# TensorE's order in two slots: the cross attention's scores and sums of values in front of the attention's values

## What was changed

Two numbers of TensorE's order change. `scores2` goes from 8.5 to 6.9 and `values2` from 8.5 to 6.95, so that each stands in front of its slot's attention values (7 and 7.1) and no longer behind them. No instruction is added or removed, and the other engines' orders are as they were.

```diff
                     2: [(3.5, lambda: turned(g1_ln, LN * c + 4, x1, g2_turn)), (4.5, lambda: queries2(c)),
-                        (8.5, lambda: scores2(c, b))],
-                    3: [(5.7, lambda: turn_p2(c)), (8.5, lambda: values2(c, b))],
+                        (6.9, lambda: scores2(c, b))],
+                    3: [(5.7, lambda: turn_p2(c)), (6.95, lambda: values2(c, b))],
```

## The program it belongs to

```python
x = layernorm(x + sparse_attention(x))          # top 64 scores of a causal row
x = layernorm(x + cross_attention(x, ctx))
x = layernorm(x + experts(x))

# cross attention
q = split(x @ wq.T + bq); k = split(ctx @ wk.T + bk); v = split(ctx @ wv.T + bv)
attn = softmax(einsum('bhqd,bhkd->bhqk', q, k) / 4)
out = einsum('bhqk,bhkd->bhqd', attn, v) @ wo.T + bo
```

## The kernel as it stood

| what | value |
|---|---|
| median of 3 runs | 1670.14 us |
| the profiled execution, its span | 1658.44 us, 1656.6 us |
| TensorE (PE) busy | 1269.5 us (77%) |
| VectorE (DVE) busy | 1352.0 us (82%) |
| ScalarE (ACT) busy | 1169.5 us (71%) |
| GpSimd (POOL) busy | 918.6 us (55%) |
| mean granted TensorE clock | 0.837 of full speed |

### One profiled run, no edit

How to read it: one execution, slowest core, us unless ns; L and a number is a source line. 1 busy time by engine, 2 the same in 40 slices (tenths; PEclk the granted TensorE clock), 3 DMA queues, 4 the chain that set the end, 5 groups by cost and what they waited for, 6 DMA issues and landing times. The chain is left out here.

```text
span 1656.6 us, 26324 instructions
## 1 busy us (share of the span) xinstructions
PE 1269.5 (77%) x6475; PEld 995.7 (60%) x6475; DVE 1352.0 (82%) x3197; ACT 1169.5 (71%) x3186; POOL 918.6 (55%) x1492
## 2 busy tenths in 40 slices
PE   5378887785889787776688888786688889776587
PEld 2256675564767575564666666465576767565465
DVE  7689989988788999988878899999868585989811
ACT  1287787885879787885687777786687887887321
POOL 4547785543748675643547675653455565444323
PEclk8588897887899998786698899687698999798588
DMA  7000000000000000000000000000000000000000
GB/s 222 0 5 4 18 1 20 1 1 26 2 24 1 24 1 20 1 1 13 14 8 18 8 17 8 14 1 7 14 1 21 7 15 8 14 1 4 14 4 17
DMA packets 21858, 24.66 MB, mean 15 GB/s; under 512 B 3881, under 2 KB 19266, under 8 KB 21698
## 3 DMA queue, kind: packets, MB, share of 16 engines
q1 hardware_dynamic: 18128, 20.66, 4.0%
q10 hardware_dynamic: 3570, 2.24, 0.5%
HBM read 20.73 MB, written 2.17 MB: 14 GB/s over the span
## 5 line engine op out<-in xcount | busy, mean ns | idle before, releaser
L1018 PE MATMUL psPU<-w_o,w_q 128*128 128x240 f32 x1024 | 303.5, 445 | 73.2 <-DVE keep L1353 73.1
L566 POOL TENSOR_TENSOR prob<-prob,keep 128x128 f32<-128x128 f32 (+3 forms) x256 | 250.1, 997 | 160.5 <-DVE keep L1353 160.2
L1018 PEld LDWEIGHTS psPU<-w_o,w_q 128*128 128x128 f32 x1024 | 224.6, 233 | 136.4 <-issue 114.6
L999 PE MATMUL psSF<-k_t,q_h 128*128 128x256 f32 (+3 forms) x512 | 223.2, 536 | 83.6 <-ACT S_all L759 46.7
L598 POOL TENSOR_TENSOR thresh<-fetched,turn_to 128x2 f32<-128x2 f32 x96 | 70.1, 731 | 315.6 <-DVE fetched L1420 315.4
L1339 DVE TENSOR_TENSOR_SCAN count<-apart,twos 128x128 f32<-128x128 bf16 (+3 forms) x256 | 216.1, 885 | 13.5 <-ACT apart L805 10.5
L796 ACT ACTIVATE over<-S_all,thresh 128x128 bf16<-128x128 f32 (+3 forms) x256 | 142.2, 565 | 85.4 <-POOL thresh L598 72.5
L1026 PEld LDWEIGHTS psO<-v_s,prob_t 128*128 128x128 f32 x1280 | 172.0, 206 | 11.0 <-issue 7.1
L1010 PE MATMUL psPU<-ident,prob 128*128 128x128 f32 x640 | 117.5, 303 | 70.5 <-ACT prob_t L840 64.5
L1026 PE MATMUL psO<-v_s,prob_t 128*128 128x17 f32 x1280 | 165.9, 267 | 0.5 <-ACT prob_t L836 0.5
L1374 DVE MAX8 eight<-count 128x8 f32<-128x512 f32 (+2 forms) x332 | 156.7, 514 | 9.8
(11 more groups left out here) (205 smaller groups left out, 2918.9 us busy)
## 6 DMA issues: line engine op xcount, KB each, us to landing
gate_b<-gate_rows SPq DMA_DIRECT2D x16, 512.0 KB, 3.6
w<-in_w SPq DMA_DIRECT2D x2, 2048.0 KB
x_rows<-in_x SPq DMA_DIRECT2D x16, 128.0 KB, 2.2
out<-fin SPq DMA_DIRECT2D x16, 128.0 KB
x_n<-in_x_t SPq DMA_DIRECT2D x12, 128.0 KB, 3.6
w_qkv<-in_w_qkv SPq DMA_DIRECT2D x1, 768.0 KB, 5.9
prob_t<-in_x_t SPq DMA_DIRECT2D x4, 128.0 KB, 3.3
gate_b<-in_ctx_t ACTq DMA_DIRECT2D x4, 128.0 KB
```

What stands on the lines that cost most here:

```text
L566: nc.gpsimd.tensor_tensor(E, E, keep[k][:, 0:W], ALU.mult).then_inc(prob_ready, 1)
L999: nc.tensor.matmul(out, q_h[h % 4][:, :], k_t[:, h // 8, ds(half_of(b) * T, W)], start=True, stop=False)
L1018: nc.tensor.matmul(psP[:, 0:WARM], w_q2[:, 0, 0:P], w_o[:, 0, 0:WARM], start=True, stop=True)
```

## Forecast, written ahead of the run

The prediction took VectorE, busy for 82% of the span, to bound the kernel. Its terms, 4 + 1 - 8, summed to a loss of 3 us: 1673 us, expected between 1660 and 1687 us.

## Timing with the edit

The kernel now needs 1.4% more time.

The changed kernel takes 1686.53 us (median of 7 runs), the kernel before 1666.71 us in the same series (7 runs). The ratio is 1.0141, with a 95% interval of 1.0118 to 1.0163: slower by 1.4%, some 23.5 us by this ratio (the two medians lie 19.8 us apart). The profiled executions' spans are 1684.6 and 1656.6 us, 28.0 us apart. VectorE's busy time is nearly the same (1354.3 after 1352.0 us), so the loss is VectorE's idle time. TensorE's busy time rose by 21.0 us (1269.5 to 1290.5), though its 6475 matmuls are the same.

A forecast was written before the change was run, and what follows sets the result against it.

The forecast's parts named there:

- a loss of 3 us: Whole kernel: the predicted sum, 4 + 1 - 8 us, giving 1673 us, within the bound of no change.
- the values filled a hole: Slot shown: attention values run on TensorE from 722.29 to 724.14, before the gelus end at 726.4; size 1.85 us.
- the cross attention's scores could hardly start sooner: Scores wait for gelus in 8 of 16 tiles; only the other eight can start earlier, by at most 1.85 us.
- The gain of 4 + 1 us: VectorE's waits: 4 us less for the cross attention's scores, 1 us less for the sums of values.
- half the values' time: Eight tiles not waiting for gelus: at most 9 us from earlier scores, of which half, 4 us, was counted.
- the strongest way to the other side: TensorE's hole before the gelus grows by 1.85 us, clock falls, matmuls behind take twice as long: about 1688 us; slower overall 0.28.
- The cost of the order, put at 8 us: Next slot's attention scores come later by 1.16 us in some 20 slots; 8 us of this reaches VectorE.
- 23 us of delay on TensorE: Later attention scores on TensorE: 1.16 us in each of some 20 slots, 23 us in all.
- a third reaches it: VectorE has other work at hand, so a third of TensorE's 23 us delay was let through: 8 us.

## Looking back

### Why the prediction was wrong

The kernel became 1.41% slower, some 23.5 us, where the prediction's sum gave a loss of 3 us. The main cause is that the attention values, independent work that had filled TensorE's hole while it waited for ScalarE, now stand behind that wait: TensorE idles longer and works off the values, and what follows them, at the low clock. With nothing but the two waits moved in front of the values the kernel lost 2.37%. With the new order and spare matmuls in the hole it lost only 0.64%.

- **That the values filled a hole, and that the cross attention's scores could hardly start sooner, was right.** TensorE's waits for the experts' gelus rose from 8 tiles and 15.3 us to 14 tiles and 27.8 us, and VectorE's wait for the scores stayed at 53.9 after 52.8 us.
- **The gain of 4 + 1 us did not come.** The prediction gave the eight tiles that did not wait for the gelus half the values' time. In six of those TensorE now waits for them as well: before, their gelus had ended only 0.6 to 0.8 us ahead of the values. In four of the six VectorE's wait for the scores did fall, by 0.3 to 0.5 us each; in three other tiles, where the scores' own matmuls now ran at a lower clock than before, it grew by 0.5 to 1.4 us.
- **The failed step: the low clock was kept out of the sum, as the strongest way to the other side.** The prediction named it with 1688 us (its own terms give 1689) and left it to the tail, though matmuls behind such holes ran slow already in its own rows: the cross attention's scores took 2.85 us, and 1.95 us where the clock held, the sums of values 3.63 us. In a slot of one of the four widest tiles the hole grew from 2.37 to 4.05 us, and the stretch behind it with a lowered granted clock (down to 0.50) from 4.5 to 11.2 us; the values, which had run in front of the hole at 1.00, now took 3.43 instead of 1.85 us. The next slot's attention scores started 6.13 instead of 2.64 us after the cross attention's, and ScalarE waited 2.85 us for them. Filling the hole took back 1.41 - 0.64 = 0.77%, about 12.8 us, some half of the loss. For the low clock that is rather too little, as the values of these slots stayed at it in most of the widest tiles: all attention values still took 180.8 us, against 165.9 before and 185.4 with the change.
- **The cost of the order, put at 8 us, is not measured by itself.** It was a third of 23 us of delay on TensorE. The 10.6 us that the new order still cost with the spare matmuls bound it from above, with the rest of the low clock in them. In the one widest tile in which the clock held, the sums of values started 15.0 us after the cross attention's scores, against 14.1 us with the same spare matmuls in the old order: 1.0 us for the order. In the other three, with the clock low, it was 20.0 us, as with the change: 5.0 us more for the clock.
- **The way to VectorE was longer than "a third reaches it".** Late attention scores made ScalarE late, and in the widest tile shown ScalarE's copy for the sums of values began 19.0 us after the cross attention's scores, where it was 13.9 us. So VectorE paid one stage on: 10.4 to 20.6 us for the sums of values, 15.6 to 23.2 us for the projection behind them.

The Trainium skill, page "TensorE: Matmul & The Clock Gate", Part 1, says that the gate knows a half and a full rate and sets it by how busy the engine has been of late. The trace agrees on the two rates: 1.00 and 0.50 in neighbouring stretches, 0.63 where the change falls within one. That it goes by how busy the engine was is not shown by itself: behind the four holes of 2.37 us before the change, with the same work in front of them, the clock fell three times and held once over the cross attention's scores.

Each half alone cost nearly as much as the other (the scores 1.02%, the sums of values 0.93%), and the two together less than their sum. A part of it that all changed orders share is the last tile: VectorE's longest wait there is 18.6 to 19.0 us in their five traces, after 13.3 us before and 13.1 us with the spare matmuls in the old order. The change moved no matmul there; the same matmuls ran longer at the low clock (16 passes of values 3.44 instead of 1.91 us). Why the clock rose later there stays open, as do why the spare matmuls held the clock in one tile and not in the others, and how the loss divides exactly between order and clock.

### What to carry to other kernels

On an engine that runs in order, a piece that has nothing to wait for is worth most right in front of a wait: moving the waiting piece ahead of it does not bring the awaited thing sooner, it only pushes the ready work behind. Ask first what the hoisted piece waits for and when that ends; if it ends after the ready work does, there is nothing to gain. And price a hole on TensorE twice: the work that no longer fits in it, and the matmuls behind it at half the clock, which in the widest tiles here was the larger part (5.0 against 1.0 us). When spare work is meant to hold the clock, read every slot that it stands in: here the clock held in one of the four widest tiles and fell in the other three.

### What the runs showed of the hardware

- The low clock came mostly behind the hole and not in it. In the 4 us of idle time shown the granted clock still read 1.00; it read 0.63 over the next 2.8 us of work and 0.50 over the 5.4 us after that. It can fall inside a hole too: in a hole of 1.6 us before the change it read 0.89. The matmuls behind a hole pay for it, not those in front (16 passes of values: 1.85 us in front, 3.43 us behind).
- The length of the hole alone did not decide. Before the change each of the four widest tiles has a hole of 2.37 us in front of the cross attention's scores; these then ran at a granted clock of 0.64 to 0.71 in three tiles and at 1.00 in the fourth (2.65 to 2.93 us, and 1.95 us).
- The mean granted clock told nothing: 0.837 in the profiled execution before and 0.837 after, though the kernel had lost 1.4%; the idle stretches at the full clock count in it. TensorE's busy time for the same 6475 matmuls did tell, 1269.5 to 1290.5 us. With the spare matmuls in the old order the mean was 0.850, and the time did not change (0.9996): in this kernel it mattered which matmuls ran at the low clock, not only how many.
